# A graph layer's edges in 168 tiles of 128 rows, where 170 tiles held 125 edges and three spare rows each

## The chip, the cores and the metric

The kernel runs on one core of a Trainium2 chip. The metric is the device time of one execution in microseconds (us), lower is better; the profile calls the stretch from the first to the last instruction the span. Engines: TensorE (PE; PEld is its weight load), VectorE (DVE), ScalarE (ACT), GpSimd (POOL), SyncE (SP, which only issues DMAs here).

## The reference

There are 1250 nodes with 512 features and 21250 directed edges, sorted by destination, with 64 attributes each. All data is fp32. x is normalised per row, then a graph layer and a product-key memory layer each add to it:

```python
edge_feat = concatenate([x[src], x[dst], edge_attr], axis=-1)
h = mish(edge_feat @ W1 + b1)
messages = mish(h @ W2 + b2)
agg = segment_sum(messages, dst, num_segments=x.shape[0])
u = mish(concatenate([x, agg], axis=-1) @ W3 + b3)
y = x + u @ W4 + b4                    # then layernorm with gamma, beta
...
# memory layer: per node and head (8 heads) the best 8 of 256 x 256 keys
inner = einsum('bd,bhkd->bhk', x, w_down[indices])
vals = relu(inner) * softmax(scores)
out = einsum('bhk,bhkd->bd', vals, w_up[indices])
```

## The kernel before, in words

The host lays the data out; the kernel then has three stages.

**Node projections** (to about 95 us, lines 152 to 331). Ten tiles of 128 nodes (1250 and 30 rows of zeros) are normalised and multiplied by the two node parts of W1, giving the tables P (source part) and Q (destination part and b1) in HBM. Two tables `agg_d` are set to zero. VectorE also tests the order of the edges (`rising`, lines 277 to 284): it compares each row of the destination table with the row under it (L282) and counts the places where a column doesn't rise. The count decides between two versions of the edge stage (lines 1224 to 1229): `edges(True)`, the plain one, where no column repeats a destination, and `resolve()` with `edges(False)`, which finds repeated destinations in a tile and adds their messages with one more matrix product before they are scattered.

**Edges** (about 95 to 945 us, lines 971 to 1178). The edge list is reshaped to rows x ET tiles, so tile t is column t: it holds every ET-th edge of the sorted list. R is 128 rows, ET is the number of tiles, 170 before. In rows 125, 126 and 127 of each tile are spare edges: source 0 to 29, destination 1250 to 1279 (rows that nothing reads), attributes zero. Per tile:
- GpSimd gathers 128 rows of P and of Q by index (L1017), two steps ahead of their use, into one of four buffers, and scatter-adds the finished messages to one of the two `agg_d` tables (L1031).
- TensorE multiplies the attributes with W1's last part, for two tiles at a time (L1166), transposes the tile's hidden rows (four transposes, L1150), and multiplies them with W2 (four products, two records each, L1173).
- VectorE adds attribute product and the two gathered rows (L1096, L1098), adds b2 (L1089), and does its part of mish (L1117, L1128). It copies index columns for two tiles at a time (L1103, L1136).
- ScalarE does Exp, Square, Ln and Exp of mish over 1024 columns, the first layer of tile t together with the second of tile t - 4 (L1057, L1066, L1049, L1060; LAG is 4), and copies the transposes from PSUM (L1071).
- SyncE loads attributes for two tiles (L982), and after the first five such loads the weights of the last stage (lines 993 to 999).

The order is written out by hand: every engine runs `step(c, i)` for c = 0, 1, 2, ..., in which it works on tiles c, c - 1, c - 2 and so on. `run` (lines 372 to 380) writes out the steps below FIRST, loops over passes of four steps from FIRST to LAST, and writes out the rest. FIRST is 12 and LAST is ET - 2 = 168: 39 passes. SyncE has a loop of its own over pairs of tiles (lines 1000 to 1004). Waits are on semaphores that count steps.

**Nodes and memory layer** (about 945 us to the end, lines 505 to 969). Per tile of 128 nodes: W3, W4, two layernorms, the key search, then 64 gathered rows of 4 KB a node (L555, a ring of 24 slots), a dot product on VectorE (L834), a scaled diagonal on ScalarE (L681), and a product on TensorE that sums (L967). It works on the same ten tiles whatever ET is.

CPT is the number of columns that `resolve` takes at a time: ET // NT = 17 before.

Of the kernel before, what the change touches and what calls it, by code (L numbers as in the profile page):

```python
# [6 lines left out]
def gnn_peer_kernel(nc, x, src_cols, dst_cols, dst_row, ea_t, W1, b1, W2, b2, W3, b3, W4, b4,  # L7
# [15 lines left out]
    NODES, D = x.shape  # L23
    OUT = out.shape[0]
    EC, EDGES = ea_t.shape[0] // 2, ea_t.shape[1] * 2
    R = src_cols.shape[0]
    NT = NODES // R
    ET = EDGES // R
# [2 lines left out]
    HALF = keys_t.shape[0] // 2  # L31
    NKEYS = keys_t.shape[1] // HEADS
    PICKS = HEADS * TOPK
    CPT = ET // NT
    EPS = 1e-5
    LN2 = 0.6931471805599453
    ACT_TABLES = "natural_log_exp_and_others"
# [1 line left out]
    WIDE = 33546  # L39
    DSLOTS = 8  # L40
    RING = 24
    assert NT * R == NODES and ET * R == EDGES and CPT * NT == ET and NT % 2 == 0

    ctx = ExitStack()
    with ctx:
# [3 lines left out]
        def sem(name):  # L49
            return ctx.enter_context(nc.semaphore(name))  # L50
# [8 lines left out]
        def need(eng, s, value):  # L59

            if not isinstance(value, int) or value > 0:
                eng.wait_ge(s, value)
# [44 lines left out]
        def carve(at, rows, *dims):  # L107

            n = 1
            for d in dims:  # L110
                n *= d
            v = wide[0:rows, at:at + n]
            if len(dims) == 2:
                v = v.rearrange("p (a b) -> p a b", a=dims[0])
            elif len(dims) == 3:
                v = v.rearrange("p (a b c) -> p a b c", a=dims[0], b=dims[1])
            return v, at + n
# [12 lines left out]
        at = 0  # L130
        xt, at = carve(at, R, NT, D)
        xn, at = carve(at, R, NT, D)
        xnT, at = carve(at, 128, 2, KC, 128)
        pq, at = carve(at, R, 4, 2, D)
        zero, at = carve(at, R, D)
        dnf, at = carve(at, R, ET)
        falls, at = carve(at, R, ET)
        st, at = carve(at, R, 2, 6)
        mv, at = carve(at, R, NT, 2)
        lv, at = carve(at, R, NT, 2)  # L140
# [193 lines left out]

        LAG = 4
        PASSES = ET + LAG
        FIRST, LAST = 12, ET - 2
        assert (LAST - FIRST) % 4 == 0
        e_ea, e_row, e_gat = sems("e_ea", 2), sems("e_row", 2), sems("e_gat", 4)
        e_E, e_T, e_W2, e_S = (sem(n) for n in ("e_E", "e_T", "e_W2", "e_S"))  # L340
# [4 lines left out]
        at = 0  # L345
        G, at = carve(at, R, 4, 2, D)
        X, at = carve(at, R, 4, 2 * D)
        U, at = carve(at, R, 2, 2 * D)
        V, at = carve(at, R, 2, 2 * D)
        H, at = carve(at, R, 4, 2 * D)  # L350
        hT, at = carve(at, 128, 2, KC, 128)
        sel, at = carve(at, R, 2, R)
        ea, at = carve(at, 2 * EC, 2, R)
        rowb, at = carve(at, 128, 2, 2 * R)
        rowb = rowb.bitcast(i32)
        gix, at = carve(at, R, 2, 4)
        gix = gix.bitcast(i32)
        six, at = carve(at, R, 4)
        six = six.bitcast(i32)
        dcol, at = carve(at, R, 2, 1)  # L360
# [32 lines left out]
        at = 0  # L393
        ring, at = carve(at, R, RING - 1, 2 * D)

        ring = [ring[:, k, :] for k in range(RING - 1)] + [b12[0:R, :, :].rearrange("p a n -> p (a n)")]
        A, at = carve(at, R, 2, D)
        MU = A[:, 1, :]
        XN, at = carve(at, R, 2, D)
        aT, at = carve(at, 128, KC, 128)  # L400
        xnT3, at = carve(at, 128, KC, 128)
        MX, at = carve(at, R, D)
        x2n, at = carve(at, R, D)
        xfn, at = carve(at, R, D)
        xqT, at = carve(at, 128, KC, 128)
        qh, at = carve(at, 128, 2, 128)
        xc, at = carve(at, R, 2, D)
        xr, at = carve(at, R, 2, D)
        sty, at = carve(at, R, 6)
        mvy, at = carve(at, R, 2)  # L410
        lvy, at = carve(at, R, 2)
# [3 lines left out]
        junk, at = carve(at, R, 2, D)  # L415
        dg, at = carve(at, R, DSLOTS, 128)
        eq, at = carve(at, R, D)
# [553 lines left out]
        def edges(plain):  # L971
# [4 lines left out]
            with nc.Block() as block:  # L976
                @block.sync
                def _(sp):
                    def load(g, j):
                        if g < ET // 2:  # L980
                            need(sp, e_E, 2 * (g + 2 * j) - 2)
                            sp.dma_start(ea[:, g % 2, :], ea_t[:, bass.ds((g + 2 * j) * R, R)])\  # L982
                              .then_inc(e_ea[g % 2], 16)
                        q = -1 if plain else g - 3
                        if q >= 0:
                            need(sp, e_sel, 2 * (q + 2 * j) - 2)
                            sp.dma_start(rowb[:, q % 2, :],
                                         dst_row[0:1, bass.ds((q + 2 * j) * (2 * R), 2 * R)].to_broadcast([128, 2 * R]))\
                              .then_inc(e_row[q % 2], 16)
                    for g in range(5):  # L990
                        load(g, 0)

                    for dst_, src_ in ((w3x[:, :, :], W3[0:D, :]), (w3a, W3[D:2 * D, :]), (w4, W4), (wq[:, :, :], Wq)):
                        sp.dma_start(dst_, src_.rearrange("(k p) n -> p k n", p=128)).then_inc(c_wlate, 16)
                    sp.dma_start(keys[:, :], keys_t).then_inc(c_wlate, 16)
                    sp.dma_start(bqc[:, :], bq_cols).then_inc(c_wlate, 16)
                    for dst_, v in ((b3b, b3), (b4b, b4), (gab, gamma), (beb, beta)):
                        sp.dma_start(dst_[:, :], v.rearrange("(a n) -> a n", a=1).to_broadcast([128, D]))\
                          .then_inc(c_wlate, 16)
                    with sp.Fori(0, (ET // 2 - 5) // 2) as j:  # L1000
                        load(5, j)
                        load(6, j)
                    for g in range(ET // 2, ET // 2 + 3):
                        load(g, 0)
                    nodes_sp(sp)

# [173 lines left out]
        def resolve():  # L1180

            at = 0
            rows0, at = carve(at, 128, 2, CPT * R)
            rows0 = rows0.bitcast(i32)
            dc, at = carve(at, R, CPT)
            dd, at = carve(at, R, CPT)
            mm, at = carve(at, R, CPT)
            cnt, at = carve(at, R, ET)
            hit, at = carve(at, R, 4, R)
            n_rx = sem("n_rx")  # L1190
            with nc.Block() as block:
                @block.sync
                def _(sp):
                    for t in range(NT):
                        need(sp, n_dup, (t - 1) * CPT)
                        sp.dma_start(rows0[:, t % 2, :],
                                     dst_row[0:1, t * (CPT * R):(t + 1) * (CPT * R)]
                                     .to_broadcast([128, CPT * R])).then_inc(n_row[t % 2], 16)

                @block.vector  # L1200
                def _(dve):
                    def doubles(t):
                        need(dve, n_rx, t)
                        dve.tensor_copy(dc[:, :], dstf[:, t * CPT:(t + 1) * CPT]).then_inc(n_dc, 1)
                        dve.wait_ge(n_dc, t + 1)
                        dve.wait_ge(n_row[t % 2], 16 * (t // 2 + 1))
                        for k in range(CPT):
                            need(dve, n_dup, t * CPT + k - 3)
                            dve.scalar_tensor_tensor(
                                hit[:, k % 4, :], rows0[0:R, t % 2, k * R:(k + 1) * R], dc[:, k:k + 1],  # L1210
                                before[0:R, 0:R], ALU.is_equal, ALU.mult,
                                accum_out=cnt[:, t * CPT + k:t * CPT + k + 1]).then_inc(n_dup, 1)
                        dve.tensor_scalar(dd[:, :], dc[:, :], -1.0, dummy[:, 0:1], ALU.mult, ALU.add).then_inc(n_dd, 1)
                        dve.wait_ge(n_dup, (t + 1) * CPT)
                        dve.wait_ge(n_dd, t + 1)
                        dve.scalar_tensor_tensor(mm[:, :], cnt[:, t * CPT:(t + 1) * CPT], 0.0, dd[:, :],
                                                 ALU.is_gt, ALU.mult).then_inc(n_m, 1)
                        dve.wait_ge(n_m, t + 1)
                        dve.tensor_tensor(sidx[:, t * CPT:(t + 1) * CPT], mm[:, :], dc[:, :], ALU.add).then_inc(n_rx, 1)
                    for t in range(NT):  # L1220
                        doubles(t)
                    dve.wait_ge(n_rx, NT)

        not_rising = nc.values_load(shared[:, :], min_val=0, max_val=1)
        with nc.If(not_rising == 0):
# [48 lines left out]
```

## Time and profile before

| | us |
|---|---|
| median of 3 runs | 1982.35 |
| lowest and highest run | 1980.65 and 1983.32 |
| the profiled execution's own time | 1983.17 |
| its span | 1981.5 |

The mean granted TensorE clock of the profiled execution is 0.963 (1.0 is 2.4 GHz). The rows below come from that execution. A matrix product of fp32 operands stands in the profile as two records. Shares such as 95% busy are busy time over the stretch named; a wait is put down to what ended it; "issue" in the chain is time in which the engine waited for nothing that the profile shows.

### The profile page before, as it was taken

What the parts mean: (1) busy time and instruction counts of PE and PEld (TensorE: products, weight loads), DVE (VectorE), ACT (ScalarE), POOL (GpSimd) and SP (SyncE); (2) the same over time, 40 slices, a digit from 0 to 9 for tenths busy, and PEclk for the clock granted to TensorE, in tenths of its full rate; (3) what the DMA queues carried; (4) which work ended last, traced back from release to release, by engine and by line L of the source; (5) the groups of instructions that cost most, each with busy time, mean ns of one, the idle gap of its engine ahead of it and who ended that gap; (6) DMA issues with size and microseconds to landing.
All of it is one profiled execution on the core that took longest, in us unless ns stands there. A gap on an engine that the chain in (4) does not pass through costs nothing.

```text
span 1981.5 us, 26722 instructions
## 1 busy us (share of the span) xinstructions
PE 1779.0 (90%) x5258; PEld 819.1 (41%) x5258; DVE 1440.0 (73%) x3483; ACT 1096.8 (55%) x1779; POOL 1360.1 (69%) x1186
## 2 busy tenths in 40 slices
PE   7869999999999999999869998989798979898887
PEld 3324444444444444444335444445343434444321
DVE  2157888888888888887376878787778777878854
ACT  1168999999999999899213333333233323333322
POOL 2076888888888888886147577767676766676775
PEclk9989999999999999999979999999899989999899
DMA  8396888888888888887259799989898989898997
GB/s 297 125 310 126 168 171 170 167 169 171 170 167 169 169 171 169 168 169 145 47 199 374 292 401 360 406 321 400 341 377 313 404 339 363 318 403 318 385 393 305
DMA packets 176295, 516.71 MB, mean 261 GB/s; under 512 B 21984, under 2 KB 33247, under 8 KB 176065
## 3 DMA queue, kind: packets, MB, share of 16 engines
q0 software_dynamic: 145600, 475.08, 77.2%
q1 hardware_dynamic: 28176, 36.19, 5.2%
q10 hardware_dynamic: 2416, 4.46, 0.6%
q14 instruction: 85, 0.69, 0.1%
q8 instruction: 18, 0.29, 0.1%
HBM read 454.89 MB, written 60.76 MB: 260 GB/s over the span
## 4 chain that ended last, share of the span: by engine, by line
PE 53%; DVE 14%; issue 13%; ACT 7%; DMA 3%; POOL 2%; SPq 1%; DVEq 0%; ACTq 0%; POOLq 0%
PE bank L967 17%; PE bank L1173 15%; PE bank L858 5%; PE bank L1166 4%; ACT wide L1060 4%; PE bank L901 4%; PE bank L913 4%; DVE wide L1089 3%; PE bank L1150 3%; DVE wide L1128 3%; POOL wide L555 2%; DVE wide L834 2%; DMA wide<-in_w_du,w 1%; ACT wide L1071 1%; DMA wide<-in_ea_t 1%
## 5 line engine op out<-in xcount | busy, mean ns | idle before, releaser
L555 POOL DMA_INDIRECT wide<-in_w_du,w x620 | 656.0, 1058 | 330.4 <-issue 145.9
L967 PE MATMUL bank<-wide 128*128 128x512 f32 x1240 | 590.7, 626 | 94.6 <-ACT wide L681 90.9
L1173 PE MATMUL bank<-w,wide 128*128 128x512 f32 x1360 | 621.9, 600 | 0.0
L834 DVE SCALAR_TENSOR_TENSOR wide<-wide,w 128x512 f32<-128x512 f32 x620 | 435.8, 750 | 101.2 <-DMA wide<-in_w_du,w 88.6
L967 PEld LDWEIGHTS bank<-wide 128*128 128x128 f32 x1240 | 238.1, 199 | 435.0 <-issue 235.3
L681 ACT ACTIVATE wide<-ident,w 128x128 f32<-128x128 f32 x640 | 232.4, 397 | 321.2 <-DVE wide L834 310.6
L1173 PEld LDWEIGHTS bank<-w,wide 128*128 128x128 f32 x1360 | 245.8, 191 | 308.4 <-issue 308.2
L1031 POOL DMA_INDIRECT agg_d<-wide x170 | 289.7, 1704 | 68.0 <-issue 27.1
L1017 POOL DMA_INDIRECT wide<-P_d,wide x170 | 205.5, 1209 | 124.6 <-DVE wide L1103 73.8
L1128 DVE SCALAR_TENSOR_TENSOR wide<-wide 128x1024 f32<-128x1024 f32 (+1 forms) x174 | 209.1, 1202 | 62.9 <-ACT wide L1060 62.7
L1057 ACT ACTIVATE wide<-wide 128x1024 f32<-128x1024 f32 (+1 forms) x174 | 179.4, 1031 | 93.0 <-DVE wide L1089 86.4
L1017 POOL DMA_INDIRECT wide<-Q_d,wide x170 | 174.1, 1024 | 52.0 <-issue 52.0
L1060 ACT ACTIVATE wide<-wide,ln 128x1024 f32<-128x1024 f32 (+1 forms) x174 | 194.2, 1116 | 0.0
L1089 DVE TENSOR_TENSOR wide<-bank,b 128x512 f32<-128x512 f32 x170 | 116.9, 688 | 101.8 <-PE bank L1173 101.8
L1066 ACT ACTIVATE wide<-wide 128x1024 f32<-128x1024 f32 (+1 forms) x174 | 177.9, 1023 | 5.0 <-DVE wide L1117 4.9
L1049 ACT ACTIVATE wide<-wide 128x1024 f32<-128x1024 f32 (+1 forms) x174 | 178.7, 1027 | 0.1
L603 ACT ACTIVATE wide<-bank,bqc 128x128 f32<-128x128 f32 x80 | 29.2, 367 | 257.1 <-PE bank L901 256.9
L1150 PE MATMUL bank<-ident,wide 128*128 128x128 f32 x680 | 107.5, 281 | 47.7 <-DVE wide L1128 27.2
L1150 PEld LDWEIGHTS bank<-ident,wide 128*128 128x128 f32 x680 | 78.5, 142 | 164.4 <-DVE wide L1128 67.6
L1117 DVE TENSOR_SCALAR wide<-wide 128x1024 f32<-128x1024 f32 (+1 forms) x174 | 121.6, 699 | 5.1 <-ACT wide L1057 5.0
L740 DVE MAX8 w<-bank 128x8 f32<-128x256 f32 x160 | 60.3, 418 | 89.5 <-PE bank L913 89.5
L1098 DVE TENSOR_TENSOR wide<-wide 128x512 f32<-128x512 f32 x170 | 120.6, 710 | 5.9
(108 smaller groups left out, 1553.8 us busy)
## 6 DMA issues: line engine op xcount, KB each, us to landing
wide<-in_w_du,w POOLq DMA_INDIRECT x620, 7.0
agg_d<-wide POOLq DMA_DIRECT2D x22, 256.0 KB, 10.7
wide<-in_ea_t SPq DMA_DIRECT2D x85, 64.0 KB, 3.3
wide<-in_x SPq DMA_DIRECT2D x20, 256.0 KB, 6.4
wide<-agg_d SPq DMA_DIRECT2D x20, 256.0 KB, 8.0
w1a<-in_W SPq DMA_DIRECT2D x4, 1024.0 KB, 11.0
wide<-P_d,wide POOLq DMA_INDIRECT x170, 4.4
wide<-Q_d,wide POOLq DMA_INDIRECT x170, 3.8
```

The lines of the kernel that those rows point to most:

```text
L555: pool.indirect_dma_start(out=ring[k], out_offset=None, in_=w_du, in_offset=bass.IndirectOffsetOnAxis(ap=idx[:, s, j:j + 1], axis=0), boun ...
L681: act.activation(dg[:, j % DSLOTS, 0:R], ident[0:R, 0:R], ACT.Relu, scale=inner[:, s, j:j + 1]).then_inc(f_dg, 1)
L834: dve.scalar_tensor_tensor(junk[:, j % 2, :], ring[j % RING][:, 0:D], prob[:, s, h, k:k + 1], xc[:, s, :], ALU.mult, ALU.mult, accum_out=i ...
L967: pe.matmul(banks[s][0:R, :], dg[:, j % DSLOTS, 0:R], ring[j % RING][:, D:2 * D], start=(j == 0), stop=(j == PICKS - 1)).then_inc(f_pe, 1)
L1017: pool.indirect_dma_start(out=G[:, k, m, :], out_offset=None, in_=table, in_offset=bass.IndirectOffsetOnAxis(ap=gix[:, m, k:k + 1], axis=0 ...
L1031: pool.indirect_dma_start(out=agg_d[t % 2], out_offset=bass.IndirectOffsetOnAxis(ap=six[:, k:k + 1], axis=0), in_=H[:, k, D:2 * D] if plai ...
L1049: act.activation(v, v, ACT.Ln, bias=1.0).then_inc(e_ln, 1)
L1057: act.activation(U[:, p % 2, lo:hi], X[:, p % 4, lo:hi], ACT.Exp).then_inc(e_u, 1)
L1060: act.activation(v, v, ACT.Exp, bias=ln2[0:R, :], scale=-1.0).then_inc(e_r, 1)
L1128: dve.scalar_tensor_tensor(H[:, p % HS, lo:hi], V[:, p % 2, lo:hi], 1.0, X[:, p % 4, lo:hi], ALU.subtract, ALU.mult, reverse0=True).then_i ...
L1150: last = pe.transpose(Tb[t % 2][:, 128 * k:128 * k + R], H[:, t % HS, 128 * k:128 * (k + 1)], ident[0:R, 0:R])
L1173: last = pe.matmul(Wb[t % 2][0:R, :], hT[:, t % 2, k, 0:R], w2[:, k, :], start=(k == 0), stop=(k == KC - 1))
```

## The change

The edge list of 21250 is laid out in 168 tiles of 128 rows (21504 places, 254 of them spare, at the end of the list) in place of 170 tiles of 125 edges and three spare rows. The number of tiles on the host is the even number that covers the edges, raised until 12 divides it; 84 pairs give 168. Rows 0 to 125 of every tile and row 126 of the first 82 hold edges; the spare edges in row 126 have destinations 1250 to 1264, those in row 127 have 1265 to 1279. In the kernel ET becomes 168, CPT a constant 12 with its own count of chunks (CHUNKS, 14) in `resolve`, FIRST 14 (so that the passes between FIRST and LAST = 166 still come to a multiple of four steps: 38), and the pair that SyncE's loop leaves over, 83, is written out behind it.

```diff
--- before.py
+++ after.py
@@ -31,7 +31,8 @@
     HALF = keys_t.shape[0] // 2
     NKEYS = keys_t.shape[1] // HEADS
     PICKS = HEADS * TOPK
-    CPT = ET // NT
+    CPT = 12
+    CHUNKS = ET // CPT
     EPS = 1e-5
     LN2 = 0.6931471805599453
     ACT_TABLES = "natural_log_exp_and_others"
@@ -39,7 +40,7 @@
     WIDE = 33546
     DSLOTS = 8
     RING = 24
-    assert NT * R == NODES and ET * R == EDGES and CPT * NT == ET and NT % 2 == 0
+    assert NT * R == NODES and ET * R == EDGES and CPT * CHUNKS == ET and ET % 2 == 0 and NT % 2 == 0
 
     ctx = ExitStack()
     with ctx:
@@ -334,7 +335,7 @@
 
         LAG = 4
         PASSES = ET + LAG
-        FIRST, LAST = 12, ET - 2
+        FIRST, LAST = 14, ET - 2
         assert (LAST - FIRST) % 4 == 0
         e_ea, e_row, e_gat = sems("e_ea", 2), sems("e_row", 2), sems("e_gat", 4)
         e_E, e_T, e_W2, e_S = (sem(n) for n in ("e_E", "e_T", "e_W2", "e_S"))
@@ -1000,7 +1001,7 @@
                     with sp.Fori(0, (ET // 2 - 5) // 2) as j:
                         load(5, j)
                         load(6, j)
-                    for g in range(ET // 2, ET // 2 + 3):
+                    for g in range(5 + 2 * ((ET // 2 - 5) // 2), ET // 2 + 3):
                         load(g, 0)
                     nodes_sp(sp)
 
@@ -1191,7 +1192,7 @@
             with nc.Block() as block:
                 @block.sync
                 def _(sp):
-                    for t in range(NT):
+                    for t in range(CHUNKS):
                         need(sp, n_dup, (t - 1) * CPT)
                         sp.dma_start(rows0[:, t % 2, :],
                                      dst_row[0:1, t * (CPT * R):(t + 1) * (CPT * R)]
@@ -1217,9 +1218,9 @@
                                                  ALU.is_gt, ALU.mult).then_inc(n_m, 1)
                         dve.wait_ge(n_m, t + 1)
                         dve.tensor_tensor(sidx[:, t * CPT:(t + 1) * CPT], mm[:, :], dc[:, :], ALU.add).then_inc(n_rx, 1)
-                    for t in range(NT):
+                    for t in range(CHUNKS):
                         doubles(t)
-                    dve.wait_ge(n_rx, NT)
+                    dve.wait_ge(n_rx, CHUNKS)
 
         not_rising = nc.values_load(shared[:, :], min_val=0, max_val=1)
         with nc.If(not_rising == 0):
@@ -1241,12 +1242,18 @@
     rows, used = 128, 125
     nodes, d = a["x"].shape
     more = rows * (nodes // used) - nodes
+    edges = a["src"].size
+    tiles = 2 * (-(-edges // (2 * rows)))
+    while tiles % 12:
+        tiles += 2
+    left = rows * tiles - edges
+    at = np.arange(edges, rows * tiles)
+    share = more // (rows - edges // tiles)
+    spare = ((at // tiles - edges // tiles) * share + at % tiles % share).astype(a["dst"].dtype)
+    src = np.concatenate([a["src"], spare]).reshape(rows, tiles)
+    dst = np.concatenate([a["dst"], nodes + spare]).reshape(rows, tiles)
     ea = a["edge_attr_64"]
-    tiles = a["src"].size // used
-    spare = (np.arange((rows - used) * tiles, dtype=a["dst"].dtype) % more).reshape(tiles, -1).T
-    src = np.concatenate([a["src"].reshape(used, tiles), spare])
-    dst = np.concatenate([a["dst"].reshape(used, tiles), nodes + spare])
-    ea = np.concatenate([ea.reshape(used, tiles, -1), np.zeros((rows - used, tiles, ea.shape[1]), ea.dtype)])
+    ea = np.concatenate([ea, np.zeros((left, ea.shape[1]), ea.dtype)]).reshape(rows, tiles, -1)
     keys = a["L0_ffn_keys"]
     heads, halves, n_keys, width = keys.shape
     laid = {
```

## Rows read from the trace of the kernel before

**Rows 1.** Page, part 1: busy us (share of the span) xinstructions of each engine.

```profile
PE 1779.0 (90%) x5258; PEld 819.1 (41%) x5258; DVE 1440.0 (73%) x3483; ACT 1096.8 (55%) x1779; POOL 1360.1 (69%) x1186
```

**Rows 2.** Windows; columns: us, busy us (count) per engine, PEclk, DMA share, GB/s.

```profile
500.00:700.00 200.00, 190.54 (x578) 84.02 (x576) 161.58 (x267) 182.00 (x207) 162.16 (x125) 1.00 0.82 170
...
1000.00:1982.00 982.00, 864.69 (x2532) 411.02 (x2531) 735.63 (x2296) 313.70 (x847) 676.77 (x640) 0.94 0.92 354
```

**Rows 3.** Chain of waits, edge stage, one turn; columns: start us, us, what.

```profile
865.18 0.66 PE bank L1150 x4
865.83 1.06 PE bank L1166 x4
866.89 3.65 PE bank L1173 x8
...
870.56 0.70 DVE wide L1089
...
872.31 0.93 ACT wide L1060
...
874.29 0.58 ACT wide L1071
```

**Rows 4.** Chain of waits, transposes that open a pair, first two passes and loop exit.

```profile
157.99 0.65 PE bank L1150 x4
...
167.61 0.66 PE bank L1150 x4
...
177.37 0.65 PE bank L1150 x4
...
913.61 0.66 PE bank L1150 x4
```

**Rows 5.** Page, part 5, two edge lines; after the bar: busy us, mean ns of one | idle before.

```profile
L1173 PE MATMUL bank<-w,wide 128*128 128x512 f32 x1360 | 621.9, 600 | 0.0
...
L1057 ACT ACTIVATE wide<-wide 128x1024 f32<-128x1024 f32 (+1 forms) x174 | 179.4, 1031 | 93.0 <-DVE wide L1089 86.4
```

**Rows 6.** DMA view, 300 to 800 us: queue share; issues with KB and median landing.

```profile
q0 software_dynamic: 31388, 81.21, 79.3%
...
wide<-in_ea_t SPq DMA_DIRECT2D x52, 64.0 KB, 3.3
...
wide<-P_d,wide POOLq DMA_INDIRECT x103, 4.4
```

**Rows 7.** Timeline of ScalarE, written-out steps behind the loop: start us, us, instruction.

```profile
910.10 1.06 ACT L1057 ACTIVATE wide<-wide 128x1024 f32<-128x1024 f32 x1 [0.85 <-DVE wide L1089]
...
914.47 1.04 ACT L1057 ACTIVATE wide<-wide 128x1024 f32<-128x1024 f32 x1
```

**Rows 8.** Timeline of TensorE, 100 to 160 us, after the weight burst.

```profile
146.51 2.08 PE L1166 MATMUL bank<-w1c,wide 64*128 64x512 f32 x4 [9.87 <-DMA wide<-in_ea_t]
```

**Rows 9.** Chain of waits, the attribute tile behind the weight burst: start us, us, what.

```profile
126.91 19.56 DMA wide<-in_ea_t
```

**Rows 10.** One line of the order test: duration ns min/median/max, first and last start us.

```profile
L282 DVE TENSOR_TENSOR wide<-dstf,wide x1: 336/336/336, 17.3 to 17.3; 127x170 f32<-127x170 f32 x1
```

**Rows 11.** Page, part 5, the scatter-adds of the edge stage.

```profile
L1031 POOL DMA_INDIRECT agg_d<-wide x170 | 289.7, 1704 | 68.0 <-issue 27.1
```

**Rows 12.** Windows in the node stage, columns as in rows 2.

```profile
1196.00:1206.00 10.00, 5.25 (x12) 2.20 (x11) 9.62 (x36) 1.46 (x4) 6.51 (x6) 0.84 1.00 370
1206.00:1216.00 10.00, 10.00 (x20) 4.20 (x19) 9.83 (x27) 4.26 (x12) 6.72 (x6) 0.82 0.77 258
```

**Rows 13.** Products of the look-up: duration ns min/median/max, first and last start us.

```profile
L967 PE MATMUL bank<-wide x1240: 592/592/1222, 1034.8 to 1972.9; 128*128 128x512 f32 x178
```

**Rows 14.** Chain of waits, ScalarE's first node copy.

```profile
947.34 0.59 ACT wide L568
```

## The prediction

> **What bounds the kernel now.** I read the page's head first, then the stages, then the chain inside the stage that the change touches. The profiled execution took 1983.17 us, of which 1981.5 are the span and 1.67 lie around it; the median of the three runs shown is 1982.35. The busy shares of the whole span [rows 1] say little, since three stages with different limits are averaged. The windows [rows 2] separate them: the edge stage holds TensorE busy for 95% of its time at a granted clock of 1.00, ScalarE at 91%, VectorE and GpSimd at 81%, and the DMA engines at 0.82; the node stage from 1000 us on has another picture, DMA at 0.92 and a clock of 0.94.
>
> The change touches the number of edge tiles, so the question is what one edge tile costs on the path. The reader should see two things. First, in the chain of waits [rows 3] one turn of 9.7 us takes in two tiles: transposes (L1150), edge-attribute products for a pair (L1166), the W2 products (L1173, 3.65 us), the bias add on VectorE (L1089), ScalarE's Exp (L1057, L1060), its PSUM copy (L1071), then the next pair's transposes. No DMA and no GpSimd piece stands in it. Second, the starts of the transposes that open a pair [rows 4] repeat as evenly as a clock: 157.99, 167.61, 177.37 us, and 913.61 us for the last pass's exit. Written-out steps 0 to 11 come ahead of the loop; the start at 157.99 is step 12, the loop's first, and 913.61 is step 168, the first behind it. So 156 steps take 755.62 us, 4.844 us a tile. Inside a pass of four steps the first pair takes 9.62 us (157.99 to 167.61) and the second, which holds the jump back, 9.76 us (to 177.37); 9.62 + 9.76 = 19.38, and 39 passes give 755.8, which closes with the 755.62.
>
> **Do full rows cost more than spare ones?** No instruction knows a spare row from a real one: every edge instruction already works on 128 rows [rows 5], and each gather issues 128 rows, spare ones included. So a tile of 126 or 127 real edges costs what a tile of 125 costs, and only the number of tiles counts. The gathered rows change (three spare sources per tile were nodes 0 to 29), which could move a landing, but gathers land in 4.4 us (median) and are issued two steps ahead of use with four buffers, and the software queue's packets fill 79.3% of the DMA time [rows 6]. The gather engine's landings are not in the chain. Taken at 0; the bounds are 0 and, where the DMA cover goes, the case below.
>
> **Part by part.**
> - *170 tiles become 168.* The loop makes 38 passes in place of 39: -19.38 us. FIRST goes from 12 to 14, so steps 12 and 13 stand in the written-out head: one pair without a jump, +9.62 us. Sum -9.76 us. Bounds: if the 0.14 us does not belong to the jump, an average pair goes, -9.69, or the short one, -9.62. A low bound for two tiles is TensorE's own work, 2 × (3.65 + 0.66) + 1.06 = 9.68 us by the chain's pieces, or two bare ScalarE turns of 4.37 us, where ScalarE alone sets the pace (its Exp starts at 910.10 and 914.47 [rows 7]), -8.74. I take -9.76: the rows of the loop itself are nearest.
> - By the Trainium skill, Advanced Engine Details and Errata, section Control Flow Timing, a compare-and-branch takes about 108 ns. By that the pair with the jump would be 9.73 and the sum -9.73; the row has 0.14 us, and it decides.
> - *The written-out head grows by two steps on every engine.* More code, no more executed instructions. Whether code arrives late shows as time to issue. At step 12, where the loop is entered, nothing extra stands: the pair takes 9.62 like all later ones. Taken at 0. The weight burst is nearby: the attribute tile of pair 5 lands 19.56 us after its issue behind 6 MB of weights (by their shapes), and TensorE stands idle 9.87 us for it [rows 8, 9]. It is pair 5 (steps 10 and 11), in the head before and after, issued by the first pass of SyncE's loop in both. SyncE makes 39 passes in place of 40 and writes pair 83 out behind them; it waits on TensorE's products there as in the loop. Taken at 0; bounds: the neighbourhood could move by the length of one 64 KB landing, 3.3 us [rows 6], either way.
> - *Fewer of everything else.* Two tiles fewer mean 4 gathers and 2 scatter-adds fewer on POOL's queue and one attribute load fewer on SP's. All lie beside the 9.7 us turn. The sorted-order test works on 168 columns for 170: its comparison takes 0.336 us in the first 20 us [rows 10], 1% of it is nothing.
> - *The tail.* LAST stays ET - 2, so the eleven written-out steps and the short last passes are the same ones; the node stage's first rows are loaded beside them. 0.
> - *Resolve part.* CHUNKS, CPT, the row load: only in the branch that isn't taken. The trace of before has 170 scatter-adds from the plain path and no row of the other path's copy (L1078) [rows 11]. The new layout keeps it so: column t holds edges t, t + 168, ... of a sorted list, so two neighbours in a column are equal only where a node has over 168 incoming edges (the average is 17), real destinations are under 1250, row 126's spare ones 1250 to 1264, row 127's 1265 to 1279.
> - *The node stage* does the same work on 10 tiles with the same sums. It starts 9.8 us sooner.
>
> Sum: 1983.17 - 9.76 = 1973.4 for the profiled execution, 1982.35 - 9.76 = **1972.6** for the median, 0.49% less.
>
> **The rivals.**
> 1. *The node stage gives it back (no change, or slower).* It is the one stage whose time isn't a fixed rhythm. After the look-up's finish TensorE sits half idle (5.25 of 10 us busy, 1196 to 1206) and its granted clock is 0.84, then 0.82 in the next 10 us [rows 12]; its products take 592 ns at 2.4 GHz and up to 1222 ns where it fell to 1.2 GHz [rows 13]. A mean of 0.94 over 982 us [rows 2] is 2 × 0.06 × 982 = 118 us at the low level. A stretch at the low level costs at most half its length, so 19.5 us more at it (118 to 137.5) would eat the 9.76; beyond that the change is slower. 10% more of such time would give back 5.9: 1978.5, which is no change. For it: all times in the stage shift against the clock's changes. Against: three runs of before lie within 2.7 us, though nothing ties them to one phase either. The Trainium skill says of this (TensorE: Matmul & The Clock Gate, Part 1) that the gate's window is "free-running — it doesn't reset when your kernel starts". By that, the shift is one more draw of what the three runs already drew, and 2.7 us is its size; the trace alone can't show it. Time if it decides: 1978.5 to 1984. Chance 0.05 of no change, 0.02 of slower.
> 2. *The ring's transfers get slower or faster by where they land.* Five index arrays lose 8 bytes a partition, so all tensors declared behind them, the ring of the node stage among them, move in SBUF. The stage's DMA share is 0.92: 1% on its transfers is 0.01 × 0.92 × 982 = 9.0 us where they set the pace, but PE is busy 88% too, so at most a part of it. Nothing in the trace bears a difference out, of either sign. A third of it either way gives 1969.6 to 1975.6; that is the main width of my range. Chance of over 3 us: 0.08, split evenly.
> 3. *The saving is smaller, since the stage waits for something else.* If gathers or the burst set the start, the last tiles would only follow at ScalarE's pace: -8.74 us and some 1 us of displaced burst, 1974.6. Chance 0.08. The even rhythm over 39 passes speaks against it.
> 4. *The change doesn't do what it says*: the order test finds a column that doesn't rise, and the resolving branch runs. Then 168 comparisons of about 0.33 us (the nearest row [rows 10]) = 55 us, and one more product of 128x512 per tile, a quarter of 3.65 us = 0.91, × 168 = 153 us on the engine that is full: 1972.6 + 208 = about 2181. The layout above speaks against it; chance under 0.01.
>
> **How the numbers follow.** The forecast case has 0.77, rivals 3 and 2 0.08 each, rival 1 0.07 (rival 4 inside its rounding). The range reaches from 1969.5 (rival 2's good side, rounded) to 1976.5 (rival 2's bad side, 1975.6, and 1.0 for how far the highest run of before lies over its median). Rival 3 lies inside; rival 1 and the far ends of rival 2 are left out, some 0.15 in all. A measurement of this kernel can tell about 0.2%, 4.0 us: faster is below 1978.4. Faster 0.93, same 0.05, slower 0.02.
>
> **What would show it.** The pairs' starts still 9.62 and 9.76 us apart, now with step 166 (first behind the loop) some 9.7 us sooner than 913.6 less the start's own shift, about 903.9; TensorE's edge products (L1173) 1344 for 1360 [rows 5], gathers and scatters 168 each; ScalarE's first node copy (L568) at 937.6 in place of 947.34 [rows 14]; TensorE's wait for the attribute tile near 9.9 us still; node stage of the same length within 3 us and its clock 0.94. Wrong would be: another pair time, a longer wait near 146 us, a node stage longer by over 4 us, or a row of L1110 or L1078.

## The result, and the profile after

| | before | after |
|---|---|---|
| median of 4 runs, us | 1981.94 | 1970.14 |
| lowest and highest | 1980.65 and 1983.32 | 1967.65 and 1970.47 |
| the profiled execution, us | 1983.17 | 1970.19 |
| its span, us | 1981.5 | 1966.8 |

The ratio is 0.9937, with a 95% interval of 0.9924 to 0.9951: 12.5 us less (9.7 to 15.1) by the ratio, 11.8 by the medians. The forecast was 9.8 us less. So the direction holds and the tiles' price is there, but the gain was larger: the median of after lies just inside the range's foot of 1969.5 us, and the ratio times the median of before (0.9937 × 1981.94 = 1969.45) just under it. The study below is about the 2 to 3 us that the forecast lacks. Lines of the changed kernel stand one higher than before from the second changed line on (L1150 is L1151, L1173 is L1174).

Does the edge stage run as before? First the page of the changed kernel, part 1 and part 5, against [rows 1, 5, 11]:

```profile
PE 1769.2 (90%) x5230; PEld 814.0 (41%) x5230; DVE 1432.6 (73%) x3470; ACT 1088.9 (55%) x1769; POOL 1352.8 (69%) x1180
...
L1174 PE MATMUL bank<-w,wide 128*128 128x512 f32 x1344 | 614.5, 600 | 0.0
...
L1032 POOL DMA_INDIRECT agg_d<-wide x168 | 287.0, 1708 | 66.0 <-issue 26.5
```

The counts are those of 168 tiles on the plain path: 8 × 168 = 1344 products, 168 scatter-adds, a mean of 600 ns as before. The windows of the changed kernel, columns as in [rows 2]:

```profile
500.00:700.00 200.00, 190.54 (x578) 84.02 (x577) 161.53 (x267) 182.12 (x207) 162.30 (x124) 1.00 0.82 170
1000.00:1967.00 967.00, 856.60 (x2488) 405.02 (x2488) 727.20 (x2258) 311.99 (x842) 676.95 (x640) 0.94 0.93 359
```

The edge window repeats [rows 2] to the second decimal on TensorE. In the chain of waits of the changed kernel, the transposes that open a pair (start us, us, what), against [rows 4]:

```profile
158.10 0.66 PE bank L1151 x4
...
167.76 0.65 PE bank L1151 x4
...
177.39 0.66 PE bank L1151 x4
...
187.15 0.65 PE bank L1151 x4
...
904.07 0.66 PE bank L1151 x4
```

158.10 is step 12, now written out; 167.76 is step 14, the loop's first. The loop's pairs take 9.63 us (to 177.39) and 9.76 us (to 187.15), the jump in the second, as read from before. 904.07 is step 166, behind the loop; 903.9 was expected. The first node copy, against [rows 14], and the products that follow it in the changed kernel's chain:

```profile
937.67 0.59 ACT wide L569
...
938.30 8.83 PE bank L859 x16
947.13 10.30 PE bank L920 x24
```

The copy starts at 937.67 (937.6 was expected): from step 12 to this copy the kernel before took 947.34 - 157.99 = 789.35 us, the changed one 937.67 - 158.10 = 779.57, 9.78 us less. All that the forecast priced is there. The rest stands outside the edge stage, in the nodes and memory layer (the node stage). In the chain of before the same first W3 products took longer, though nothing about them had changed:

```profile
947.97 9.93 PE bank L858 x16
957.89 10.30 PE bank L919 x24
```

And by the view of one line, the dot products (L834, then L835) start at 1033.4 and the last add of the outputs at 1973.6 us before, 1022.7 and 1959.5 us after: 940.2 against 936.8 us for the same work. (The profiled execution of after also has 3.4 us outside its span, where before has 1.7, so the two spans differ by more than the two times.)

### The profile page after: what moved, and what is told of

The parts are those of the page before. It is cut to its first block, busy times and chain, and to the rows that moved or that the text cites. A ratio compares the mean times of both kernels' runs of the same rounds, so it can differ in the third digit from the quotient of the medians.

```text
span 1966.8 us, 26542 instructions
## 1 busy us (share of the span) xinstructions
PE 1769.2 (90%) x5230; PEld 814.0 (41%) x5230; DVE 1432.6 (73%) x3470; ACT 1088.9 (55%) x1769; POOL 1352.8 (69%) x1180
## 4 chain that ended last, share of the span: by engine, by line
PE 53%; DVE 14%; issue 13%; ACT 7%; DMA 5%; POOL 2%; SPq 1%; DVEq 0%; ACTq 0%; POOLq 0%
PE bank L968 17%; PE bank L1174 15%; PE bank L859 5%; PE bank L1167 4%; ACT wide L1061 4%; PE bank L902 4%; PE bank L914 4%; DMA wide<-in_w_du,w 3%; DVE wide L1090 3%; PE bank L1151 3%; DVE wide L1129 3%; POOL wide L556 2%; DVE wide L835 2%; ACT wide L1072 1%; DMA wide<-in_ea_t 1%
## 5 line engine op out<-in xcount | busy, mean ns | idle before, releaser
L1174 PE MATMUL bank<-w,wide 128*128 128x512 f32 x1344 | 614.5, 600 | 0.0
L835 DVE SCALAR_TENSOR_TENSOR wide<-wide,w 128x512 f32<-128x512 f32 x620 | 435.8, 750 | 99.1 <-DMA wide<-in_w_du,w 89.3
L1174 PEld LDWEIGHTS bank<-w,wide 128*128 128x128 f32 x1344 | 242.8, 191 | 304.8 <-issue 304.6
L1018 POOL DMA_INDIRECT wide<-P_d,wide x168 | 201.2, 1197 | 126.0 <-DVE wide L1104 75.8
L1151 PE MATMUL bank<-ident,wide 128*128 128x128 f32 x672 | 106.4, 281 | 46.7 <-DVE wide L1129 26.8
L1151 PEld LDWEIGHTS bank<-ident,wide 128*128 128x128 f32 x672 | 77.6, 141 | 162.2 <-DVE wide L1129 67.3
```

Source lines behind the costliest of these rows:

```text
L835: dve.scalar_tensor_tensor(junk[:, j % 2, :], ring[j % RING][:, 0:D], prob[:, s, h, k:k + 1], xc[:, s, :], ALU.mult, ALU.mult, accum_out=i ...
L1018: pool.indirect_dma_start(out=G[:, k, m, :], out_offset=None, in_=table, in_offset=bass.IndirectOffsetOnAxis(ap=gix[:, m, k:k + 1], axis=0 ...
L1151: last = pe.transpose(Tb[t % 2][:, 128 * k:128 * k + R], H[:, t % HS, 128 * k:128 * (k + 1)], ident[0:R, 0:R])
L1174: last = pe.matmul(Wb[t % 2][0:R, :], hT[:, t % 2, k, 0:R], w2[:, k, :], start=(k == 0), stop=(k == KC - 1))
```

## The experiments

Unless said otherwise each ratio is to the kernel before, run beside it on the same chip; 0.001 is 2.0 us.

**The changed kernel again** (no edit).

> The changed kernel again, to size what goes beyond the forecast of 9.8 us. The edge theory (two tiles at 4.84 us, the rest a draw of the node stage's rhythm) expects 9.5 to 10 us less than before in the median, give or take 1.5, and the pairs' starts 9.62 and 9.76 us apart. The place theory (the index arrays' smaller rows move all later tensors in SBUF, and the node stage gets faster by that) expects again about 12 us less.

Measured 0.9941 (0.9928 to 0.9954), 11.7 us less; a repeat beside other kernels, below, gave 0.9940. So the surplus is no accident of the first measurement, and a draw as the only cause gets unlikely. The profiled execution shows that draws exist all the same. Its chain of waits has:

```profile
936.81 7.13 PE bank L859 x16
943.95 10.30 PE bank L920 x24
```

The same 16 records took 8.83 us in the profile of the same kernel above, 7.13 here, and 9.91 in its third profile. TensorE stands idle for 3.60 us ahead of them; in the windows of the changed kernel the granted clock was 0.69 from 940 to 945 us, and how many of them run at 1.2 GHz differs from execution to execution. So the 1.1 us by which these products were shorter after than before (8.83 for 9.93) lie inside the scatter of one kernel and need no other cause.

**Old places in SBUF.** Behind each of the five index arrays:

```diff
+        sb("pad0", [R, 8])
```

> The changed kernel with 32 bytes of unused space behind each of the five index arrays, so that every later tensor lies where it lay before the change. Edge theory: the same time as the changed kernel, within 1.5 us. Place theory: 2 us slower than the changed kernel, some 10 us less than before.

Measured 0.9941 (0.9928 to 0.9954), the very ratio of the changed kernel beside it.

**New places in the kernel before.**

```diff
+        sb("pad0", [R, 24])
         dummy = sb("dummy_row", [R, 1])
```

> The kernel before, with 96 unused bytes ahead of the tensors behind the index arrays, so that the wide buffer and the weights start at the same remainder of 256 bytes (128) as in the changed kernel. Edge theory: 0, within 1.5 us. Place theory: 2 us faster than before.

Measured 1.0002 (0.9993 to 1.0011). The place theory falls with these two: moving back leaves the ratio where it was, and moving there gives +0.4 us, with 1.4 us less as the far end of its interval, where 2 less were expected.

**The old number of tiles in the new layout** (and CPT 10).

```diff
-    while tiles % 12:
-        tiles += 2
+    tiles = 170
...
-        FIRST, LAST = 14, ET - 2
+        FIRST, LAST = 12, ET - 2
```

> The changed kernel with the edges laid out in 170 tiles (FIRST 12, CPT 10): full layout rule, old number of tiles. Edge theory: the number of tiles alone counts, so 0 against before, within 1.5 us, and 913.6 us for the first pair behind the loop. If the other layout of spare edges were worth something by itself, some 2 us faster than before.

Measured 0.9999 (0.9987 to 1.0011). The layout is worth nothing that can be told by itself; the gain hangs on the number of tiles, or on what has to change with it.

**172 and 180 tiles** (`tiles = 172`, `tiles = 180`; FIRST stays 14).

> The changed kernel with 172 tiles (FIRST 14, CPT 4). Edge theory: one pass of four steps more than 168 tiles, so 19.4 us over the changed kernel and 9.7 over before, and 923.4 us for the first pair behind the loop if it starts at 158. A theory in which a pair of tiles is worth 11.5 us (the measured difference) expects 23 us over the changed kernel and 11.5 over before.

> The changed kernel with 180 tiles of some 118 edges and 10 spare rows (FIRST 14). Edge theory: three passes more than 168 tiles, 3 x 19.38 = 58.1 us over the changed kernel, and the pairs' starts still 9.62 and 9.76 us apart, since a row costs the same whether spare or not. With 11.5 us a pair it would be 69 us over. If real rows cost more than spare ones, the pair time would be shorter than 9.69.

172 tiles: 1.0033 (1.0021 to 1.0045), 6.5 us over before, where 9.7 was expected. 180 tiles: 1.0228 (1.0206 to 1.0250), 45.1 us over, 56.8 over the changed kernel by the ratios (58.1 expected, 69 by the rival). The pair theory of 11.5 us falls, and a spare row costs what a real one costs. The chain of the kernel with 180 tiles, with 118 real edges a tile:

```profile
856.13 0.66 PE bank L1151 x4
...
865.88 0.65 PE bank L1151 x4
...
875.50 0.66 PE bank L1151 x4
...
885.26 0.65 PE bank L1151 x4
```

9.75, 9.62 and 9.76 us, as ever. But now 168, 172 and 180 tiles agree, within their intervals, with a line of 4.84 us a tile that passes 2 to 3 us under the kernel before. What these three share and before does not is FIRST: 14, where 170 tiles had 12. Hence the next group.

**FIRST 16 with 170 tiles, FIRST 18 with 168, and 166 tiles with FIRST 12** (the last leaves out the last two edges), beside the changed kernel.

> 170 tiles as in the run with the old number of tiles, but FIRST 16: four more steps written out, one pass of the loop fewer. Edge theory: 0.1 us less than before (one jump fewer), else the same. Head theory (the 2 us beyond the forecast come from the written-out steps: their number moves all later code, and all kernels with FIRST 14 lay 2 us under the line that before sets): some 2 us less than before.

> The changed kernel with FIRST 18: four more steps written out. Edge theory: the same as the changed kernel. Head theory: another value, some 2 us off to either side, if the place of the later code matters.

> 166 tiles with FIRST 12; it leaves out the last two edges. All code stands at the places of the kernel before. Edge theory: one pass of four steps fewer than before, 19.4 us less than before, and 9.7 less than the changed kernel. Head theory: also 19.4 less than before, but only 7.5 less than the changed kernel.

> The changed kernel once more, as the partner of the other three on the same chip. Edge theory: 9.8 us less than before; a measured 11 to 12 again would say that something other than the edge stage gives 1 to 2 us.

Measured: 0.9990 (0.9980 to 1.0000), 0.9940 (0.9925 to 0.9955), 0.9901 (0.9884 to 0.9919) and 0.9940 (0.9925 to 0.9955). 166 tiles lie 19.6 us under before and only 7.7 under the changed kernel, as the head theory has it. With 4.844 us taken out per tile the kernels compare so (us against before, (ratio - 1) × 1980):

| tiles | FIRST | measured | the tiles' part | rest |
|---|---|---|---|---|
| 170 (moved in SBUF) | 12 | +0.4 | 0 | +0.4 |
| 170 (new layout) | 12 | -0.2 | 0 | -0.2 |
| 166 | 12 | -19.6 | -19.4 | -0.2 |
| 168 (four measurements) | 14 | -12.5, -11.7, -11.7, -11.9 | -9.7 | -2.8, -2.0, -2.0, -2.2 |
| 172 | 14 | +6.5 | +9.7 | -3.2 |
| 180 | 14 | +45.1 | +48.4 | -3.3 |
| 170 | 16 | -2.0 | 0 | -2.0 |
| 168 | 18 | -11.9 | -9.7 | -2.2 |

One rest alone is hardly more than its interval (2 to 4 us either way). Together they part cleanly: three of three near 0, eight of eight at -2.0 to -3.3. Pooled run by run, with the tiles' part taken out, 89 runs with FIRST 12 have a mean of 1980.6 us and 55 with a later one 1978.1: 2.5 us less, 1.8 to 3.3 by resampling (the groups of runs are not told apart in it). The granted clock is not what differs: its mean is 0.9638 with FIRST 12 (the 85 runs that list it) and 0.9635 with a later one, and among runs at the same clock the later FIRST has the smaller mean (1978.1 for 1980.5 us at 0.963, 1977.1 for 1978.9 at 0.965). In the profiles, the time from the first dot product to the last output add is 940.2, 939.6, 937.9 and 938.2 us with FIRST 12 (mean 939.0), and 936.8, 937.1, 936.8, 933.4, 933.8, 939.2, 938.4 and 932.7 with a later one (mean 936.0). The ranges overlap, one execution each, but the means part by 3.0 us, which points to the node stage.

**A later FIRST on one engine at a time**, in the kernel before (170 tiles). `run` gets a `late` of its own; four more steps are written out and the engine's loop makes one pass fewer:

```diff
-        def run(eng, step, first=0, last=ET + 9):
+        def run(eng, step, first=0, last=ET + 9, late=0):
+            start = FIRST + late
...
-                    run(act, step)
+                    run(act, step, late=4)
```

> The kernel before, with four more steps written out ahead of the loop on TensorE alone (170 tiles, three other engines as before). Head theory: some 2 us less than before if TensorE's code is what matters, else 0. Draw theory (no cause, the runs of one kernel scatter that much): 0 in all four kernels of this group.

> The same on ScalarE alone: some 2 us less than before if ScalarE's code is what matters, else 0.

> The same on VectorE alone. VectorE's waits ahead of the look-up's first products were 2.5 us less in sum in the kernels with a later FIRST, so it is the first candidate: some 2 us less than before, else 0.

> The same on GpSimd alone, whose gathers feed the node stage: some 2 us less than before if its code is what matters, else 0.

TensorE 0.9995 (0.9983 to 1.0006), ScalarE 0.9983 (0.9974 to 0.9991), VectorE 0.9989 (0.9979 to 1.0000), GpSimd 1.0002 (0.9991 to 1.0012). ScalarE's is clear, 3.4 us less (1.8 to 5.1); VectorE's is at the edge; the other two show nothing. One profile each can't tell them apart: from the first dot product to the last output add they have 936.0, 938.7, 936.3 and 940.7 us in this order, and TensorE's, without a clear gain, is the shortest.

**Filler in place of steps on ScalarE, and both engines together.**

```diff
+                    for _ in range(72):
+                        act.wait_ge(c_cst, 10)
                     run(act, step)
```

> The kernel before, with 72 waits that are met already ahead of ScalarE's edge steps (two go into one instruction; 36 more instructions ahead of the node stage in the branch that runs, as many as FIRST + 4 adds on ScalarE). The loop and the written-out steps stay as in before. Code-place theory: 2 to 3 us less than before. If the written-out steps themselves gave it: 0, or a little more.

> The kernel before, with FIRST later by four on ScalarE and VectorE. If both parts are real and add up: 4 to 5 us less than before. If they are one effect or partly the scatter of the runs: 2 to 3 less, as with a later FIRST on all engines.

Filler: 0.9990 (0.9979 to 1.0000). Both engines: 0.9979 (0.9969 to 0.9988), 4.2 us less in a kernel with the same 170 tiles and the same layout. That a later FIRST on these two engines takes time off by itself is thereby shown. A later FIRST on all four engines with 170 tiles gave 2.0 (0.9980 to 1.0000); the two intervals overlap. By its time alone the filler, 36 more instructions that wait for nothing, says little, since its interval touches 1.

The chains of waits say more. In that of before, "issue" stands ahead of a dot product of VectorE (L834) and of an operation of ScalarE (L603):

```profile
1377.87 0.04 DVEq L62
1377.90 0.40 issue
1378.30 0.11 DVE wide L834
```

```profile
1261.15 0.04 ACTq L62
1261.19 0.33 issue
1261.51 0.37 ACT wide L603
```

The same dot product in the changed kernel, and the same operation of ScalarE in the kernel with filler:

```profile
1368.08 0.04 DVEq L63
1368.12 0.04 issue
1368.16 0.11 DVE wide L835
```

```profile
1263.80 0.04 ACTq L62
1263.84 0.05 issue
1263.89 0.37 ACT wide L603
```

Record by record, over all 20 profiles, such pauses go with the code of their own engine:

- VectorE has ten of 0.35 us in each of the eight profiles in which nothing moves its code, and none of the ten in the twelve others, where three new ones stand one record later.
- ScalarE has ten of 0.24 to 0.30 us in seven profiles and none of them in the thirteen others, the filler's included; there seven new ones stand 1 to 11 records later.
- GpSimd's own pauses move too when its code does, and its kernel gained nothing.

The new places are the same for two, four and six more steps and, on ScalarE, for the filler. So it is the code ahead that moves the pauses, and not the later start of the loop.

The chain holds 3.7 to 3.9 us of issue time at all these places together where both engines' code is unmoved, and 1.3 to 1.9 us where both are moved: 1.8 to 2.5 us less, near the pooled 2.5. With ScalarE's alone moved, or with filler, it is 0.9 us less, with VectorE's alone 1.1. That lies within the measured intervals of VectorE and the filler (0 to 4.2 us), and below those of ScalarE (1.8 to 5.1) and of both engines (2.4 to 6.1), so a part is left without an account. What makes an engine pause at such a place is not shown.

One count goes with the groups without explaining them; on the pages of before and after, the two instruction queues (packets, MB, share):

```profile
q14 instruction: 85, 0.69, 0.1%
q8 instruction: 18, 0.29, 0.1%
```

```profile
q14 instruction: 84, 0.69, 0.1%
q8 instruction: 19, 0.31, 0.1%
```

q8 has 18 packets in the profile of every kernel with FIRST 12 on all engines, and 19 in those of the eight measurements with a later one in the table. But it also has 19 where only TensorE's head is longer (no clear gain), and 18 with ScalarE's and VectorE's (4.2 us less) and in the kernels with fewer dummy products below, which have FIRST 14; so this count isn't the cause.

**Fewer dummy products.** A by-product of reading the chain: the timeline of the changed kernel where the node stage starts (start us, us, instruction, idle before):

```profile
946.97 10.46 PE L920 MATMUL bank<-w3x,ident 128*128 128x512 f32 x24
...
950.42 0.69 DVE L690 TENSOR_TENSOR wide<-wide 128x512 f32<-128x512 f32 x1 [11.86 <-DMA wide<-agg_d]
952.42 0.69 DVE L690 TENSOR_TENSOR wide<-wide 128x512 f32<-128x512 f32 x1 [1.31 <-DMA wide<-agg_d]
957.27 1.04 PE L853 MATMUL bank<-ident,wide 128*128 128x128 f32 x8
```

The sums that TensorE waits for are ready at 951.1 and 953.1 us, but it multiplies dummies (`keep_clock(12)`, 24 records) until 957.3.

```diff
-                keep_clock(12)
+                keep_clock(5)
```

> The changed kernel with 5 dummy products in place of 12 ahead of the first sums' transposes in the node stage. In the changed kernel the two sums were ready at 951.1 and 953.1 us, and TensorE took them up at 957.3 us, behind dummies of 10.3 us; 7 fewer take 6.0 us off. If the path is as the chain says, 4 to 6 us less than the changed kernel (1964 to 1965); if the granted clock falls in the gap, or the node stage's own rhythm takes it up, no change.

> As the one with 5 dummy products, and the second group of them cut from 6 to 4 (they end at 982.1 us, and the row that TensorE needs next is ready at 980.1). Another 1.7 us less where the path is as the chain says, so 6 to 8 less than the changed kernel; no more than the other if the clock falls.

Measured 0.9905 (0.9883 to 0.9928) with 5, and 0.9903 (0.9878 to 0.9929) with 5 and 4. Against the changed kernel's 0.9941 (from another group of runs) that is 7 us less, 2 to 12 by the two intervals, where 4 to 6 were expected; the second cut adds nothing that can be told. The timeline with 5:

```profile
945.48 4.45 PE L920 MATMUL bank<-w3x,ident 128*128 128x512 f32 x10
949.05 0.69 DVE L690 TENSOR_TENSOR wide<-wide 128x512 f32<-128x512 f32 x1 [11.97 <-DMA wide<-agg_d]
...
949.80 0.66 PE L853 MATMUL bank<-ident,wide 128*128 128x128 f32 x4
```

The transposes now start as soon as the first sum is there. With 168 tiles and 5 dummies the kernel took 1961.7 us in the median, under both kernels of this study.

## Why the prediction was right or wrong

- *The price of a tile was right.* Step 12 to the first node copy: -9.78 us against -9.76, with the jump's 0.14 us where it was put. Spare rows cost as real ones do, shown with 180 tiles. By the place of its steps (903.9 and 937.6 against 904.07 and 937.67) this part is right to 0.2 us.
- *"More code, no more executed instructions ... Taken at 0" was the step that failed.* I looked for a price of the written-out head only where it stands, at step 12, and found none there. The runs show -2.0 to -3.3 us for a later FIRST whatever the number of tiles, and -4.2 us with the tiles unchanged and FIRST later on ScalarE and VectorE alone. By the chains of waits 1.8 to 2.5 us of it are pauses of VectorE and ScalarE in the node stage, hundreds of us later, in code that no line of the change touches. The prediction named what to look for, time to issue, but looked at step 12 alone; the chain of before has it in the node stage (0.40 us from 1377.90), and more code ahead took pauses away in place of adding them. The bound of this edit also should have had a price: it had only the neighbourhood of the weight burst.
- *One bound of the sum was no bound.* The 9.68 us called TensorE's own work for two tiles lie above the 9.62 us that a pair took in [rows 4], so they bound nothing from below. The forecast didn't rest on it.
- *The weight burst* stayed where it was: TensorE waited 9.87 us for the attribute tile before and 11.16 after, and step 12 started at 157.99 and 158.10. Over the profiles of all kernels this start lies between 156.6 and 162.0 us, whatever FIRST is; that is scatter of the executions.
- *Rival 1* (the node stage gives it back by the clock) did not come about. It named the right stage and the wrong sign. Its mechanism is real, 7.13 to 10.21 us for the first W3 products over all profiles, but is a draw of each execution; the mean granted clock is 0.94 in both windows, and no higher over the runs with a later FIRST. The Trainium skill's "free-running" (TensorE: Matmul & The Clock Gate, Part 1) fits that: the same kernel drew 7.13, 8.83 and 9.91 us.
- *Rival 2* (places in SBUF) falls: 0 and +0.4 us in two experiments. It carried the width of my range. That the result lies so close to its low end, 1969.5, is luck, as the cause is an unrelated one.
- *Rivals 3 and 4*: no sign of either. The order test kept the plain path.
- The branch cost by the Trainium skill (Advanced Engine Details and Errata, Control Flow Timing, about 108 ns) against the row's 140 ns: the changed kernel's loop has 0.13 us again (9.76 less 9.63). The difference was too small to matter to the sum.

## What to carry to other kernels

Where a stage has a fixed rhythm, read it from starts that repeat, not from busy shares: here it priced two tiles to 0.02 us of 9.8. An edit that lengthens code ahead of a stage of loosely coupled engines was worth 0.1 to 0.2% here, though it executed nothing more; the runs show it only as a gain, but a range has to allow for it on both sides. Look for it as issue time in the chain of the later stage. And look for work whose end nothing waits for but the next queue entry: dummy products that were meant to keep the clock cost some 7 us here (2 to 12), since the data arrived before they ended.

## What was not expected of the hardware

VectorE and ScalarE pause at fixed places of their node code, 0.35 and 0.24 to 0.30 us each. Their spacing to the record before is the same to 2 ns in all profiles in which that engine's code is unmoved. These places change when code is added ahead on the same engine. With later loops on these engines the kernel took less (3.4 us for ScalarE, 2.2 for VectorE at the edge of its interval, 4.2 for both), with TensorE's and GpSimd's nothing to be told from 0 (1.0 us less and 0.4 more). The chain accounts for about 2 us of the 4.2; why the pauses are there, and the rest, is open, and the packets of the instruction queues don't go with it. And one and the same kernel's first 16 W3 records took 7.13, 8.83 or 9.91 us after the same idle stretch of 3.60 us.
